# An mLSTM attention and FFN kernel: half of one gate step moved by one position, and the later 64 keys of a chunk multiplied with its later 64 queries only

### What is the reference?

```python
# per sequence: q = layernorm(x), k = v = ctx
log_f  = jax.nn.log_sigmoid(fg)
cs     = jnp.cumsum(log_f, axis=1)
fg_mat = cs[:, :, None] - cs[:, None, :]
mask   = jnp.tril(jnp.ones((Slen, Slen), dtype=bool))
log_D  = jnp.where(mask, fg_mat, -jnp.inf) + ig[:, None, :]
max_log_D = jnp.max(log_D, axis=-1, keepdims=True)
D_mat  = jnp.exp(log_D - max_log_D)
qk     = jnp.einsum('hsd,htd->hst', qh, kh) / np.sqrt(DH)
C      = qk * D_mat                       # query s sees keys t <= s only
normalizer = jnp.maximum(jnp.abs(C.sum(axis=-1, keepdims=True)), jnp.exp(-max_log_D))
h      = jnp.einsum('hst,htd->hsd', C / (normalizer + EPS), vh)
...
x = x + layernorm(h) * ln_scale           # mLSTM
y = silu(layernorm(x) @ w1 + fc1_bias)    # FFN, w1 and w2 dequantized
x = x + 0.5 * (y @ w2 + fc2_bias)
```

### What does the change do?

The second half of `side_a` on VectorE (a drain and one operation) becomes a step of its own, `side_a2`, one position later, which is behind that position's `add_part` and SiLU product. The score products of keys 64 to 127 are made with queries 64 to 127 only. Some steps of the first four chunks, and the shift of the bias in the first slots, get other positions.

```diff
 GATE = {
     "G1": (-1, 2), "G1_act": (-1, 2), "G2": (-1, 8), "G2_act": (-1, 9), "lf": (-1, 10), "cum": (-1, 11),
-    "gmax": (0, 0), "nm": (-1, 15), "side_a": (0, 0), "side_b": (0, 1), "side_b2": (0, 2), "side_c": (0, 4),
-    "exps": (0, 1), "fl": (0, 3), "rside": (0, 6), "ET": (0, 7), "fac": (0, 7),
+    "gmax": (0, 0), "nm": (-1, 15), "side_a": (0, 0), "side_a2": (0, 1), "side_b": (0, 1), "side_b2": (0, 2),
+    "side_c": (0, 4), "exps": (0, 1), "fl": (0, 3), "rside": (0, 6), "ET": (0, 7), "fac": (0, 7),
 }
 
 FIRST = {
-    "h": 16, "upd": 18, "hT": 36, "inter": 10, "arg": 8, "score": 8, "exp": 12, "hn": 29, "r": 31, "hhi": 37,
-    "hlo": 39, "hint": 22, "weigh": 15, "hout": 18, "state": 19, "h_stats": 21, "hs": 24, "x1": 24, "o_stats": 24,
-    "coef": 27, "norm": 21, "h_rstd": 21, "kg": 17, "decay": 15, "mask": 12, "v_in": 9, "x_res": 17, "res": 32,
+    "h": 16, "upd": 18, "hT": 36, "inter": 10, "arg": 9, "score": 11, "exp": 13, "hn": 30, "r": 31, "hhi": 37,
+    "hlo": 40, "hint": 22, "weigh": 15, "hout": 18, "state": 21, "h_stats": 21, "hs": 24, "x1": 24, "o_stats": 24,
+    "coef": 27, "norm": 21, "h_rstd": 21, "kg": 16, "decay": 15, "mask": 13, "v_in": 7, "x_res": 18, "res": 32,
     "b2": 32,
 }
 FIRST_GATE = {
     "G1": -13, "G1_act": -10, "G2": -10, "G2_act": -7, "lf": -4, "cum": -2, "gmax": -2, "nm": -2, "side_a": -2,
-    "side_b": -2, "side_b2": -2, "side_c": 1, "exps": 4, "fl": 4, "rside": 7, "ET": 5, "fac": 4,
+    "side_a2": -2, "side_b": -2, "side_b2": -2, "side_c": 1, "exps": 4, "fl": 4, "rside": 7, "ET": 5, "fac": 4,
 }
 
-W1_SLOT, W2_POS, SHIFT_POS = 1, 77, 2
+W1_SLOT, W2_POS, SHIFT_POS = 1, 77, 3
...
                     n = gate_due("side_a", s, pos)
                     if n >= 0:
                         dve.tensor_scalar(g_x, g_m, m_m, None, ALU.mult)
+                    n = gate_due("side_a2", s, pos)
+                    if n >= 0:
                         dve.drain()
                         dve.scalar_tensor_tensor(out=g_x, in0=g_i, scalar=m_a, in1=g_x, op0=ALU.mult, op1=ALU.add)
...
                                 for r0 in (0, P // 2):
                                     rh = slice(r0, r0 + P // 2)
-                                    last = pe.matmul(score_banks(c)[rh, e, pr * P:(pr + 1) * P],
-                                                     kT[ps, pr, c % RING, rh], qT[ps, pr, c % RING, :],
+
+                                    last = pe.matmul(score_banks(c)[rh, e, pr * P + r0:(pr + 1) * P],
+                                                     kT[ps, pr, c % RING, rh], qT[ps, pr, c % RING, r0:P],
                                                      start=True, stop=True)
```

### What did one profiled run look like?

One profiled execution on the slowest core, in us unless ns is written; L12 is line 12 of the kernel. 1 busy time (PEld: TensorE's weight loads), 2 busy tenths in 40 slices (PEclk: granted clock), 3 DMA queues, 4 the chain that ended last, 5 costly groups with the idle time before them and its releaser, 6 DMA issues.

```text
span 1755.4 us, 37144 instructions
## 1 busy us (share of the span) xinstructions
PE 1681.9 (96%) x13668; PEld 1267.1 (72%) x13668; DVE 1367.4 (78%) x2993; ACT 1207.2 (69%) x2090; POOL 1124.7 (64%) x994
## 2 busy tenths in 40 slices
PE   6679899999999999999999999999999999999998
PEld 4456677777777777777777777777777777777776
DVE  4688887878788787878878788887878878787754
ACT  5657767777676766767677676767667677666654
POOL 2358776766667666665666667576666667666654
PEclk8879999999999999999999999999999999999999
DMA  4433231222213122121312212121221312111110
GB/s 142 151 109 121 91 115 61 73 67 80 78 43 109 49 67 85 59 93 49 109 44 72 85 49 96 56 92 49 84 85 37 103 61 70 59 61 61 43 48 25
DMA packets 100054, 133.11 MB, mean 76 GB/s; under 512 B 11441, under 2 KB 44273, under 8 KB 99873
## 3 DMA queue, kind: packets, MB, share of 16 engines
q1 hardware_dynamic: 99776, 130.63, 22.6%
q10 hardware_dynamic: 96, 0.10, 0.0%
HBM read 97.14 MB, written 33.55 MB: 74 GB/s over the span
## 4 chain that ended last, share of the span: by engine, by line
PE 63%; ACT 12%; DVE 10%; POOL 7%; issue 4%; DVEq 4%; DMA 0%; ACTq 0%; POOLq 0%
PE zpsum L1026 26%; PE ypsum L1009 21%; PE bank L1206 3%; POOL ybuf L473 3%; POOL ylo L456 3%; PE bank L1184 3%; ACT yhi L569 2%; DVE ybuf L792 2%; PE bank L1169 2%; PE bank L1092 2%; ACT rside L671 2%; PE bank L1124 2%; DVE gates L920 1%; DVEq L935 1%; ACT ybuf L555 1%
## 5 line engine op out<-in xcount | busy, mean ns | idle before, releaser
L456 POOL TENSOR_TENSOR ylo<-ybuf,yhi 128x512 fp32r<-128x512 f32 x256 | 336.8, 1315 | 423.3 <-ACT yhi L569 423.1
L1009 PE MATMUL ypsum<-hhi,w 128*128 128x512 f32 x1024 | 450.9, 440 | 22.5 <-DVE ybuf L781 16.1
L1026 PE MATMUL zpsum<-w2h,yhi 128*128 128x512 f32 x1024 | 402.2, 393 | 2.6 <-POOL ylo L456 2.6
L1009 PE MATMUL ypsum<-hlo,w 128*128 128x512 f32 x1024 | 403.4, 394 | 0.0
L1026 PE MATMUL zpsum<-w2l,yhi 128*128 128x512 f32 x1024 | 402.2, 393 | 0.0
L1026 PE MATMUL zpsum<-w2h,ylo 128*128 128x512 f32 x1024 | 400.9, 391 | 0.0
L473 POOL TENSOR_TENSOR ybuf<-ybuf,vhalf 128x512 f32<-128x512 f32 x256 | 331.7, 1296 | 23.6 <-DVE vhalf L781 19.8
L781 DVE SCALAR_TENSOR_TENSOR ybuf<-ypsum,s1c,ybuf 128x512 f32<-128x512 f32 x256 | 191.0, 746 | 160.7 <-PE ypsum L1009 94.6
L565 ACT ACTIVATE vhalf<-ypsum,s1c 128x512 f32<-128x512 f32 x256 | 176.0, 688 | 169.0 <-PE ypsum L1009 167.6
L555 ACT ACTIVATE ybuf<-ypsum,b1c,s1c 128x512 f32<-128x512 f32 x256 | 198.3, 775 | 126.2 <-PE ypsum L1009 86.5
L1009 PEld LDWEIGHTS ypsum<-hhi,w 128*128 128x128 f32 x1024 | 192.2, 188 | 118.6 <-issue 40.8
(11 more groups left out here) (176 smaller groups left out, 2614.8 us busy)
## 6 DMA issues: line engine op xcount, KB each, us to landing
vaug<-in_ctx_dram SPq DMA_DIRECT2D x64, 256.0 KB, 3.4
xres<-in_x_dram SPq DMA_DIRECT2D x64, 256.0 KB, 2.6
resid_scratch<-xres SPq DMA_DIRECT2D x64, 256.0 KB, 2.0
rin<-resid_scratch SPq DMA_DIRECT2D x64, 256.0 KB, 4.5
out_dram<-rin SPq DMA_DIRECT2D x64, 256.0 KB, 3.0
xin<-in_x_dram SPq DMA_DIRECT2D x60, 256.0 KB, 2.5
cin<-in_ctx_dram SPq DMA_DIRECT2D x60, 256.0 KB, 2.6
early_x<-in_L_ffn_fc_q_dram SPq DMA_DIRECT2D x16, 256.0 KB, 3.9
```

What stands on the lines that cost most here:

```text
L456: pool.tensor_tensor(ylo[:, (u - 1) % YD, :], ybuf[:, (u - 1) % 2, :], yhi[:, (u - 1) % YD, :].bitcast(F32), ALU.subtract).then_inc(ylo_re ...
L1009: last = pe.matmul(ypsum[k % 2][:, :], w1[:, k, j * P:(j + 1) * P], ht[:, n % 2, k, :], start=ht is hhi, stop=ht is hlo)
L1026: last = pe.matmul(zpsum[m][:, :], yt, wt[:, j, :], start=j == 0 and wt is w2h and yt.tensor is yhi[:, 0, :].tensor, stop=j == NJ - 1 and ...
```

### How long did it take before?

| what | value |
| --- | --- |
| time, median of 3 executions | 1759.11 us (1758.68 to 1760.87) |
| the profiled execution, its time / its span | 1757.11 us / 1755.4 us |
| TensorE busy, whole span | 1681.9 us (96%) |
| VectorE, ScalarE, GpSimd busy | 78%, 69%, 64% |
| TensorE busy from 300 to 900 us, granted clock there | 593.34 of 600 us, 1.00 |
| TensorE busy from 60 to 90 us, granted clock there | 18.40 of 30 us, 0.79 |

### What was expected?

From about 130 us on TensorE, busy 99% of the span, sets the time. Sum: 1759 - 14 (gate step) + 1.5 (later waits) - 1 (first chunks' places) = 1745.5 us, range 1733 to 1756.

### Faster or slower?

New time over old: 1.0027, so close to no change.

The changed kernel takes 1763.13 us (median of 12 executions, 1761.86 to 1767.21), the kernel before, measured again beside it, 1758.76 us (1757.71 to 1760.87). The ratio is 1.0027, 95% interval 1.0018 to 1.0036: slower by 4.4 us. The profiled execution of the changed kernel has a span of 1760.4 us.

The account below looks back on a forecast made before the run.

Parts of the forecast that it names:

- the new places of the first chunks' steps: First four chunks: TensorE's scores come behind other work it can do while waiting for ScalarE; 1 us gained, uncertain by 3.
- the cut scores: Score products of the later 64 keys: little or nothing saved, as the earlier keys' quarters still take eight passes of 128 columns.
- The step that failed: Around the gate steps: VectorE's work stays the same and is nearly full, so 1 to 2 us come back in later waits.
- The strongest way to a slower end: Each block: fourth partial sum and head's output about 1 us late, TensorE waits there; first steps add 4 us: 1763 us.
- the mean number of columns counted: Alternative for the score stages: each would lose 0.20 us, 64 of them 13 us; no chance of its own given.

### Why was the prediction wrong?

**What was forecast.** 1745.5 us: TensorE stands about 0.9 us in each of 15 blocks because VectorE does the second gate side step ahead of fc1's second partial sum; with the step behind that sum, 14 us are gained and 1 to 2 come back in later waits. One more was counted for the new places of the first chunks' steps and nothing for the cut scores. Measured: 1763.13 us where the kernel before takes 1758.76.

**The main cause.** The moved side step stayed inside the part of VectorE's work that ends at the second partial sum of the next unit of the FFN, and made it 0.43 us longer (11.10 us from the gate scan to that sum, 10.67 before). This part, not the one wait that the profile names, set TensorE's pace. With the step alone moved the kernel took 1763.31 us, the whole loss; with only the step put back in the changed kernel it took 1758.18. With the last gate side step (`side_c`) also taken out of that part, behind the next unit's partial sum, it took 1749.64, 9 us less than the kernel before: a gain appeared only where VectorE's work ahead of that sum shrank. No run has `side_c` later with the other step at its old place, so the share of the two moves in these 9 us is not shown.

**The step that failed** is "VectorE's work stays the same and it is nearly full around the gate steps, so I expect 1 to 2 us to come back in later waits". The consequence of the full stretch was mis-sized: where 1 to 2 us were to come back, all 14 did, and 4.4 more. The kernel before had shown it, one unit after the wait, in its timeline:

```profile
1017.84 1.54 DVE L920 TENSOR_TENSOR_SCAN gates<-gates,small 128x128 f32<-128x128 f32 x1
...
1022.13 0.50 PE L1009 MATMUL ypsum<-hhi,w 128*128 128x512 f32 x1 [0.79 <-DVE ybuf L781]
...
1023.19 0.23 DVE L937 CAST gate_e<-gates 128x128 fp32r<-128x128 f32 x1
...
1023.76 0.74 DVE L781 SCALAR_TENSOR_TENSOR vhalf<-ypsum,s1c,vhalf 128x512 f32<-128x512 f32 x1
...
1027.97 0.34 DVE L948 TENSOR_SCALAR gate_e<-gates,cmask 128x128 f32<-128x128 f32 x1
...
1028.51 0.75 DVE L781 SCALAR_TENSOR_TENSOR ybuf<-ypsum,s1c,ybuf 128x512 f32<-128x512 f32 x1 [0.20 <-PE ypsum L1009]
...
1029.32 0.50 PE L1009 MATMUL ypsum<-hhi,w 128*128 128x512 f32 x1
```

VectorE finishes this sum at 1028.51 + 0.75 = 1029.26, and the product that needs it starts at 1029.32, with no wait written beside it. It was just in time, because TensorE had already stood for 0.79 us. From the gate scan at 1017.84 to here the profile writes one pause of VectorE, of 0.20 us, so a TensorE that comes 0.8 us or more earlier finds the sum not ready. Taking away the first wait makes this one, of about the same length. The changed kernel with GpSimd's bias addition moved two positions later as well shows that cleanly: the wait for the fourth partial sum was gone in the blocks, this one was 0.88 us, and a block took 104.2 us as before.

**Why it got slower and not only no faster.** "VectorE's work stays the same", said in the forecast, holds for the operations, not for their durations. At its new place the step stands beside GpSimd's bias addition (1.21 us long, 1.01 before), and the copy behind it beside GpSimd's making of `ylo` (1.15, before 0.23); two others got shorter (the product of SiLU 1.10 to 0.90, the small mask product `fl` 0.73 to 0.23). That is 0.20 + 0.92 - 0.20 - 0.50 = 0.42 us more, and the next unit's sum starts 11.10 us after the scan where it was 10.67. A block takes 104.5 us where it takes 104.1 with the side step put back. With GpSimd's bias addition two positions later the two took 0.35 and 0.23 us; the next unit's sum then started 10.72 us after the scan, because another small operation was held up later on (1.20 us where it takes 0.17). The Trainium skill, page "SBUF — State Buffer", section "SBUF: two separate sides", says that VectorE and GpSimd share one pair of ports, and that the pair is an "exclusive lock", held for the whole instruction by whoever comes first; on VectorE's side it is taken by an operation with two inputs in SBUF, against one of GpSimd that reads SBUF, or by one in a mode that uses both pairs. The traces agree: the held copy ends at 1027.27, 0.08 us after GpSimd's operation beside it (1027.19), the held step at 1026.04, 0.14 us after its own (1025.90).

**The strongest way to a slower end** was named rightly, as was its time: VectorE's fourth partial sum about 1 us later in every block (measured 0.93) and TensorE waiting there, 1763 us in all. It was given a chance of 0.04. That its total matches is luck in part: 4 us of it were to come from the first steps, which no run shows, and the second wait, at the next unit, was not in it.

**The cut scores: right.** The forecast was that a stage ends with the quarters of the array that hold the earlier 64 keys and keep 128 columns. A stage takes 1.10 us before and after; if the mean number of columns counted it would be 0.90. With the cut alone the passes with 64 columns run ahead (the last starts 0.61 us after the first of the stage) and those with 128 keep their spacing of 0.109 us (the last starts at 0.83). One step of the working does not add up: 32 passes in 1.10 us are eight groups of four and 0.14 us for each; the 0.11 us is the spacing of the starts. With the cut alone the kernel took 1756.71 us, ratio 0.9992 (0.9982 to 1.0001); its blocks are 0.1 us shorter, which the forecast left out and of which the score stages themselves hold a fifth. The Trainium skill, page "TensorEngine Tiling (Array Packing)", section "Tiling Modes", states that "Tiles operate independently"; by that rule a short tile does not help its long neighbour, and the stage's time agrees.

**The first chunks' places: no effect that can be told.** One microsecond was counted for them. With the scores cut and the side step at its old place the kernel took 1758.18 us with the new first places and 1756.71 with the old ones, medians of 10 executions that range over 1756.2 to 1759.3 and 1755.4 to 1760.7: no gain of one microsecond, and no clear loss. The changed kernel and the kernel before with the side step moved differ in the first places and in the scores, and take 1763.13 and 1763.31 us. Three profiles with the old places reach the fourth block at 292.6, 293.0 and 296.5 us, so a single profile says nothing to a microsecond there.

### What carries over to other kernels?

A wait that the profile names is worth its length only if the engine that is waited for has free time before the next thing it must deliver; follow that engine, not the waiting one, from the wait to the next hand-over, and look there for one that is only just in time. Reordering inside a full stretch moves the wait; taking work out of the stretch (here the last side step, behind the next hand-over: 1749.64 us where it was 1763.13) removed the second one. And where VectorE and GpSimd both work on SBUF, an operation's duration belongs to its place: compare the smallest and the median duration of a line before it is moved.

### What did the runs show of the hardware that was not expected?

- An operation of VectorE beside GpSimd's shows as a long operation, not as a wait. A copy of 128x128 takes 0.23 or 1.15 us, an operation on 8 columns 0.17 or 1.20, `side_c`'s first operation 0.35 or 1.12, a scan of 128x128 0.42 or 1.54. The partial sums, which read one operand from PSUM, took 0.72 to 0.76 us in all 512 cases of the kernel before. GpSimd was lengthened too: its addition of 128x512 took 1.75 us beside VectorE's SiLU product, and 1.30 in the median.
- Four products of 64x64 weights that run at once, two with 128 columns and two with 64, take the time of four with 128: 1.10 us for 32 passes either way. The short ones are done earlier (last start at 0.61 us, against 0.83 for the long ones).
- A wait of TensorE costs about 0.26 us more than the profile writes beside it. Between products of 512 columns, which start 0.23 us apart, the product behind a written wait starts 0.39 us plus the wait after the last one, and the next 0.34 us later: 14.6 us lost in 13 such waits of the twelve blocks of the kernel before, for 11.2 us written.
